# Filling a dispatch table in HBM: one 528-byte row written many times, or runs of sixteen rows, and before or after ScalarE's first copy

## The chip, the cores and the metric

The kernel runs on one core of a Trainium2 chip. The metric is the device time of one execution in microseconds (us). It was run three times: 1276.5 us is the median, 1275.42 and 1278.27 us are the ends. The engines are TensorE (PE), VectorE (DVE), ScalarE (ACT), GpSimd (POOL) and SyncE (SP). DMAs are issued by SP, ACT and POOL; all of them run on the core's 16 DMA engines.

## What is computed

One decoder layer over x of shape 64 x 64 x 128 in fp32 (4096 tokens of 128 numbers). Cut to what matters:

```
x = layernorm(x + delta_rule_attention(x))    # q, k, v projections, 4-tap convolutions, recurrence over 64 steps
x = layernorm(x + gated_expert_mlp(x))        # 8 experts, weights and choices given as inputs
x = layernorm(x + ffn_block(x))               # attention, then top-2 of 8 experts
```

The last part sends every token to two of eight experts. The kernel deals the tokens into a table in HBM, one region per expert, and works through blocks of 256 rows of it. Rows of a block that no token fills must hold an "empty row": zeros, and in column 128 the number 4 x 4096, which later marks the row as one to skip.

## The kernel before, in words

The program is a row of stages; each is a block of instruction streams, one per engine, which meet at its end. The ones that matter here, with their times in the trace:

- weights_stage (0 to 23 us): weights are loaded by SP, small columns by ACT; PE transposes the weights; POOL builds constants, among them `empty_row`, one empty row of 132 floats in each of 128 partitions (L223, L225).
- project_stage (23 to 174 us): eight groups of 512 tokens. SP loads x (`load`, L329; two buffers `xs`; the load of group g+2 waits until group g has been transposed, L336). PE transposes the group (`turn`, L346), ACT copies the transposed group from PSUM (`copy_x`, L373), PE multiplies it with four weight matrices (L357), ACT writes `pad` and `conv` from each product (L380, L382), DVE does the convolution taps (L422) and ACT and DVE the gates of v.
- scale_stage (174 to 231 us): norms of q and k, scaling; at its head ACT issues four loads of `pick_w` and `pick_e` (L478); SP stores k and q to HBM and loads them back replicated.
- delta_stage (231 to 426 us): the recurrence. Then the output projection, the gated expert layer, the attention (in which POOL scatters rows into the table, from about 800 us on) and the expert layer of the FFN, until 1275 us.

The table `slots_scr` has 34816 rows of 132 floats (528 bytes), 18.38 MB in all. In the kernel before, ACT fills it at the head of project_stage, before its first `copy_x`: 16 DMAs, each of 2176 rows, whose source is the one row of a partition read 17 times (`to_broadcast`). The order of work on ACT is the order in which the code is written: nothing behind a DMA instruction of ACT starts until ACT has issued it. The semaphore `blank` counts the landings; POOL waits for it in the attention stage (L1462), before it scatters the first tokens.

Of the kernel before, what the change touches and what calls it, by code (L numbers as in the profile page):

```python
# [35 lines left out]
P = 128  # L36
B, S, D = 64, 64, 128
# [22 lines left out]
MOST = NTOK // BS  # L60
XROWS = NE * NTOK + (NB - 2 * MOST) * BS + BS
XCOLS = D + 4
BLANKS = 16
NOWHERE = 4.0 * NTOK
LOWEST = -3.0e38

# [23 lines left out]
def dram_ap(t, offset, dims):  # L90

    return bass.AP(tensor=t.tensor, offset=offset, ap=[list(d) for d in dims])

def decoder_layer(nc, a, out):
    with ExitStack() as whole:
        def keep(name, shape, dt=F32):
            return whole.enter_context(nc.sbuf_tensor(name, shape, dt))

        def sem(name):  # L100
            return whole.enter_context(nc.semaphore(name))

        w = {
            "ident": keep("ident", [P, P]),
            "headsel": keep("headsel", [P, H]),
            "halfpow": keep("halfpow", [P, TILES * H]),
            "wT": keep("wT", [P, 4, P]),
            "wbT": keep("wbT", [P, H, HD]),
            "pinT": keep("pinT", [P, XE * XC, P]),
            "poutT": keep("poutT", [P, XE * XC, P]),  # L110
            "cols": keep("cols", [P, NCOL]),
            "taps": keep("taps", [P, 3, TAPS]),
            "bo_row": keep("bo_row", [P, D]),
        }
        scr = {n: nc.dram_tensor(n, shape, F32, kind="Internal").ap()
               for n, shape in (("k_scr", [P, NTOK]), ("q_scr", [P, NTOK]), ("gate_scr", [XE, NTOK]),
                                ("slots_scr", [XROWS, XCOLS]), ("mixed_scr", [2 * NTOK, D]))}
        for name, shape in (("ones", [P, P]), ("before", [P, P]), ("rank", [P, NE]), ("region", [P, NE]),
                            ("empty_row", [P, XCOLS])):
            w[name] = keep(name, shape)  # L120
        w["row_made"], w["blank"] = sem("row_made"), sem("blank")
        w["idle_dve"], w["idle_pool"] = keep("idle_dve", [P, 1]), keep("idle_pool", [P, 4])
        w["ln_sems"] = [sem(f"ln_{what}") for what in ("stats_done", "mean_done", "var_done", "rstd_done")]
        w["ln_stages"] = 0
        weights_stage(nc, a, w, sem)

        w["gates_stored"], w["all_gates"] = sem("gates_stored"), 2 * 16 * GATE_TURNS
        w["bT"] = keep("bT", [P, S, B])
        with ExitStack() as early:
            for name, shape in (("vT", [P, S, B]),  # L130
                                ("kT", [P, S, B]), ("qT", [P, S, B])):
                w[name] = early.enter_context(nc.sbuf_tensor(name, shape, F32))
            project_stage(nc, a, w, scr, sem)

            for name in ("krep", "qrep"):
                w[name] = [early.enter_context(nc.sbuf_tensor(f"{name}{i}", [P, HD, CH, B], F32)) for i in range(2)]
            w["stored"] = [sem(f"kq_stored{c}") for c in range(NCH)]
            w["kq_in"] = [sem("kq_in0"), sem("kq_in1")]

            w["pick_w"] = early.enter_context(nc.sbuf_tensor("pick_w", [P, B // 2, S], F32))  # L140
            w["pick_e"] = early.enter_context(nc.sbuf_tensor("pick_e", [P, B // 2, S], I32))
            w["picks_in"] = sem("picks_in")
            scale_stage(nc, a, w, scr, sem)
            delta_stage(nc, a, w, scr, sem)
        w["x1"] = keep("x1", [P, G * TILES, D])
        w["x2"] = keep("x2", [P, G * TILES, D])
        w["stats"] = keep("stats", [P, G * TILES, 6])
        with ExitStack() as middle:
            w["x1T"] = middle.enter_context(nc.sbuf_tensor("x1T", [P, NTOK], F32))
            mix_in_stage(nc, a, w, sem)  # L150
            xattn_stage(nc, w, scr, sem)

        for name in ("w1_hi", "w1_lo"):
            w[name] = keep(name, [P, NE * FC, P], F32R)
        w["margin"] = keep("margin", [P, G * TILES])
        w["totals"] = keep("totals", [P, NE])
        w["w1"] = [w["pinT"], w["poutT"]]
        w["w2"] = w["bT"][:].rearrange("p t b -> p (t b)")
        w["experts_in"] = sem("experts_in")
        w["dealt"] = [sem("dealt0"), sem("dealt1")]  # L160
        attend_stage(nc, a, w, scr, sem)
        moe_stage(nc, a, w, scr, out, sem)

def weights_stage(nc, a, w, sem):
# [3 lines left out]
    with ExitStack() as ctx:  # L169
# [43 lines left out]
        @block.gpsimd  # L213
        def _(pool):
            ident, headsel = w["ident"], w["headsel"]
            nc.gpsimd.memset(ident[:], 0.0).then_inc(made, 1)
            nc.gpsimd.memset(headsel[:], 1.0).then_inc(made, 1)
            nc.gpsimd.memset(w["halfpow"][:], -0.5).then_inc(set_up, 1)
            nc.gpsimd.memset(w["ones"][:], 1.0).then_inc(made, 1)
            for e in range(NE):  # L220
                nc.gpsimd.memset(w["rank"][:, e:e + 1], float(NE - e))
                nc.gpsimd.memset(w["region"][:, e:e + 1], float(e * NTOK))
            nc.gpsimd.memset(w["empty_row"][:], 0.0).then_inc(made, 1)  # L223
            pool.wait_ge(made, 4)
            nc.gpsimd.memset(w["empty_row"][:, D:D + 1], NOWHERE).then_inc(w["row_made"], 1)  # L225
            nc.gpsimd.affine_select(out=w["before"][:], in_=w["ones"][:], compare_op=ALU.is_gt, fill=0.0, base=0,
                                    pattern=[[1, P]], channel_multiplier=-1).then_inc(w["row_made"], 1)
            nc.gpsimd.affine_select(out=ident[:], in_=ident[:], compare_op=ALU.not_equal, fill=1.0, base=0,
                                    pattern=[[-1, P]], channel_multiplier=1).then_inc(set_up, 1)

            nc.gpsimd.affine_select(out=headsel[:], in_=headsel[:], compare_op=ALU.is_ge, fill=0.0, base=0,
                                    pattern=[[-HD, H]], channel_multiplier=1).then_inc(made, 1)
            pool.wait_ge(made, 5)
            nc.gpsimd.affine_select(out=headsel[:], in_=headsel[:], compare_op=ALU.is_ge, fill=0.0, base=HD - 1,
                                    pattern=[[HD, H]], channel_multiplier=-1).then_inc(set_up, 1)
# [59 lines left out]
    return isinstance(g, int) and g >= G - 2  # L295

def project_stage(nc, a, w, scr, sem):

# [7 lines left out]
    with ExitStack() as ctx:  # L308
# [17 lines left out]
        @block.sync  # L326
        def _(sp):
            def load(g, j):
                sp.dma_start(xs[j][:], x[bass.ds(g * GT, GT), :].rearrange("(n p) d -> p n d", p=P)  # L329
                             ).then_inc(x_in[j], 16)  # L330
            load(0, 0)
            load(1, 1)
            with sp.Fori(0, G // 2 - 1) as it:
                for j in range(2):
                    g = it * 2 + j
                    sp.wait_ge(x_turned, g + 1)  # L336
                    load(g + 2, j)

        @block.tensor
        def _(pe):  # L340
# [24 lines left out]
        def _(act):  # L365
# [4 lines left out]
            def copy_x(x, j):  # L370

                act.wait_ge(x_turned, x + 1)
                nc.scalar.activation(xT[j][:], ps_t[j][:], ACT.Identity).then_inc(xT_ready, 1)  # L373
# [16 lines left out]
                if not first(g):  # L390
                    silu_gate(g - 1, 1 - j)
            act.sem_inc(first_tap, 3)
            act.wait_ge(w["row_made"], 2)
            rows = XROWS // BLANKS
            for i in range(BLANKS):
                dst = dram_ap(scr["slots_scr"], i * rows * XCOLS, [[rows // P * XCOLS, P], [XCOLS, rows // P], [1, XCOLS]])
                act.dma_start(dst, w["empty_row"][:].unsqueeze(1).to_broadcast([P, rows // P, XCOLS])).then_inc(w["blank"], 16)
            act.wait_ge(zeroed, 2)
            copy_x(0, 0)
            all_groups(act, group)  # L400
            silu_gate(G - 1, 1)

# [169 lines left out]
def delta_stage(nc, a, w, scr, sem):  # L572
# [14 lines left out]
    with ExitStack() as ctx:  # L587
# [93 lines left out]
        def _(pool):  # L681
# [9 lines left out]
            for t in range(S):  # L691
# [8 lines left out]
                if t % 2:  # L700
                    e, turn = t // 2 % XE, t // TURN
                    part = pick_w[:, turn * PT:(turn + 1) * PT, :].rearrange("p n s -> p (n s)")
                    if t == 1:
                        pool.wait_ge(picks_in, 64)
                    pool.wait_ge(hit, t // 2 + 1)
                    nc.gpsimd.tensor_tensor(wsel[e % 2][:], wsel[e % 2][:], part, ALU.mult).then_inc(weighed, 1)  # L706

        @block.vector
        def _(dve):
# [542 lines left out]
def attend_stage(nc, a, w, scr, sem):  # L1252
# [28 lines left out]
    with ExitStack() as ctx:  # L1281
# [77 lines left out]
        def _(pool):  # L1359
# [94 lines left out]
            for j in range(2):  # L1454
                for c, t in enumerate((hh[j], hx[j])):
# [3 lines left out]
                    pool.wait_ge(numbered, 6 * j + 3 * c + 2)  # L1459
                    nc.gpsimd.tensor_copy(t[:, :, D:D + 1].rearrange("p n o -> p (n o)"), start[:, c, :]).then_inc(numbered, 1)  # L1460
                    pool.wait_ge(numbered, 6 * j + 3 * c + 3)
            pool.wait_ge(w["blank"], BLANKS * 16)  # L1462
            twin(0)
            routing_groups(group)
            output(G - 1, 1)
# [761 lines left out]
```

## Time and profile before

| | before |
|---|---|
| median of 3 runs | 1276.5 us |
| profiled execution, its time | 1277.25 us |
| its span (first to last instruction) | 1275.5 us |
| PE busy, share of the span | 847.8 us, 66% |
| DVE busy | 812.6 us, 64% |
| POOL busy | 556.0 us, 44% |
| ACT busy | 496.9 us, 39% |
| HBM read, written | 73.67 MB, 34.24 MB |
| mean granted TensorE clock | 0.783 of full speed |

Read it by stages: the busy shares are means over stages with different limits.
### The profile page before, as it was taken

Reading aid. Unit: us, or ns where it says so; the run is one execution under the profiler, and the core shown is the slowest. Engines: PE = TensorE matmul, PEld = TensorE weight load, DVE = VectorE, ACT = ScalarE, POOL = GpSimd, SP = SyncE. Lnnn points to the kernel's source line nnn. Section 1 sums busy time; section 2 is a strip of 40 time slices with the busy share of each in tenths; the row PEclk is TensorE's granted clock in tenths of the full one; section 3 lists DMA queues with packets and bytes.
Section 4 is the critical chain, followed back from the end, with each engine's and each line's share of the span. In section 5 each row is a group of like instructions: output and inputs, shape, how many; then the busy total and the mean of one; then the engine's idle time right before and its main releaser. Section 6 shows DMA issues by size and latency. Waiting matters only on the chain. (4 is left out here: it accounts for less than half of the span.)

```text
span 1275.5 us, 16412 instructions
## 1 busy us (share of the span) xinstructions
PE 847.8 (66%) x4314; PEld 678.2 (53%) x4314; DVE 812.6 (64%) x2185; ACT 496.9 (39%) x932; POOL 556.0 (44%) x663
## 2 busy tenths in 40 slices
PE   2004639367666774998998279889888721999910
PEld 2002329133333563877776068778777721999910
DVE  1004946899999365788887456866677532555556
ACT  1005745354545332444443045443444201666600
POOL 0000003565766345777776320344344371566631
PEclk9557855587787755999999579788889755999965
DMA  5998037568562116434530400000000011222232
GB/s 135 212 210 146 17 66 227 169 177 203 150 206 60 34 34 115 83 67 91 98 74 1 145 1 1 1 18 17 16 14 14 15 34 55 60 79 74 66 116 82
DMA packets 116570, 107.89 MB, mean 85 GB/s; under 512 B 18640, under 2 KB 86147, under 8 KB 116496
## 3 DMA queue, kind: packets, MB, share of 16 engines
q1 hardware_dynamic: 65312, 77.80, 23.4%
q10 hardware_dynamic: 46640, 20.69, 9.4%
q0 software_dynamic: 4544, 8.54, 2.0%
q8 instruction: 31, 0.51, 0.2%
q14 instruction: 43, 0.35, 0.1%
HBM read 73.67 MB, written 34.24 MB: 85 GB/s over the span
## 5 line engine op out<-in xcount | busy, mean ns | idle before, releaser
L1226 POOL TENSOR_TENSOR xa_hid_lo<-xa_hid,xa_hid_hi 128x512 fp32r<-128x512 f32 x96 | 134.4, 1416 | 53.3 <-ACT xa_hid_hi L1156 53.1
L1156 ACT ACTIVATE xa_hid_hi<-xa_hid 128x512 fp32r<-128x512 f32 x128 | 79.9, 632 | 118.6 <-DVE xa_hid L1193 118.5
L1193 DVE SCALAR_TENSOR_TENSOR xa_hid<-xa_ps_h,xa_gates 128x512 f32<-128x512 f32 x128 | 85.3, 685 | 38.2 <-PE xa_ps_h L1101 29.9
L698 POOL TENSOR_TENSOR qs<-state,qrep 128x512 f32<-128x512 f32 x64 | 80.7, 1271 | 65.5 <-PE ps_o L751 36.9
L535 POOL TENSOR_TENSOR vT<-vT,sc_rb 128x512 f32 (+1 forms) x8 | 12.9, 1610 | 192.3 <-DVE sc_rb L551 192.3
L422 DVE SCALAR_TENSOR_TENSOR conv<-pad,taps,conv 128x512 f32<-128x512 f32 x56 | 38.5, 748 | 89.8 <-ACT conv L382 89.8
L2021 POOL DMA_INDIRECT mixed_scr<-mo_y,mo_where x78 | 76.8, 985 | 42.2 <-POOL mo_where L2018 30.3
L357 PE MATMUL ps_p<-xT,wT 128*128 128x512 f32 x48 | 31.4, 806 | 95.9 <-ACT xT L373 95.9
L762 PE MATMUL ps_g<-wsel,esel 128*16 128x512 f32 x64 | 42.9, 760 | 72.3 <-POOL wsel L706 72.3
L751 PE MATMUL ps_o<-qs,ident 128*128 128x256 f32 x256 | 85.7, 494 | 0.0
L751 PEld LDWEIGHTS ps_o<-qs,ident 128*128 128x128 f32 x256 | 60.1, 246 | 45.3 <-issue 33.5
L1533 PEld LDWEIGHTS at_ps_c<-at_vx,at_pT 128*128 128x128 f32 x512 | 69.1, 210 | 26.0 <-DVE at_cx L1798 21.2
L1533 PE MATMUL at_ps_c<-at_vx,at_pT 128*128 128x36 f32 x512 | 70.8, 291 | 14.6 <-DVE at_cx L1798 13.9
L1514 PE MATMUL at_ps_s<-at_kx,at_qx 128*128 128x256 f32 x256 | 77.8, 458 | 0.8 <-DVE at_prob L1782 0.8
L656 ACT ACTIVATE state<-ps_state 128x256 f32<-128x256 f32 x128 | 42.3, 381 | 91.7 <-DVE ps_work L721 89.3
L2099 ACT ACTIVATE mo_gel<-mo_ps_h,mo_b 128x256 f32<-128x256 f32 x156 | 61.3, 473 | 39.4 <-PE mo_ps_h L2053 39.4
L2062 PE MATMUL mo_ps_y<-bT,mo_gel 128*128 x624 | 76.0, 275 | 0.0
L2062 PEld LDWEIGHTS mo_ps_y<-bT,mo_gel 128*128 128x128 f32 x624 | 73.0, 192 | 0.0
L1669 ACT ACTIVATE at_pT<-at_ps_p 128x512 f32<-128x512 f32 x64 | 35.0, 594 | 88.5 <-PE at_ps_p L1524 88.5
L357 PEld LDWEIGHTS ps_p<-xT,wT 128*128 128x128 f32 x48 | 11.0, 243 | 109.3 <-ACT xT L373 83.6
L1780 DVE TENSOR_REDUCE at_top<-at_ps_s 128x16 f32<-128x1024 f32 x32 | 39.2, 1224 | 41.5 <-PE at_ps_s L1514 41.0
L814 POOL TENSOR_TENSOR at_ln_rstd<-at_ln_var,halfpow 128x4 f32<-128x4 f32 x8 | 8.4, 1044 | 128.7 <-DVE at_ln_var L808 128.7
(278 smaller groups left out, 2486.0 us busy)
## 6 DMA issues: line engine op xcount, KB each, us to landing
slots_scr<-empty_row ACTq DMA_DIRECT2D x16, 1122.0 KB, 17.6
krep<-k_scr SPq DMA_DIRECT2D x64, 256.0 KB, 4.4
qrep<-q_scr SPq DMA_DIRECT2D x64, 256.0 KB, 6.6
xa_gates<-gate_scr SPq DMA_DIRECT2D x8, 2048.0 KB, 14.9
mo_rows<-slots_scr SPq DMA_DIRECT2D x39, 132.0 KB, 2.3
mo_mixed<-mixed_scr SPq DMA_DIRECT2D x8, 512.0 KB, 4.2
xs<-in_x_dram SPq DMA_DIRECT2D x8, 256.0 KB, 2.8
k_scr<-kT SPq DMA_DIRECT2D x8, 256.0 KB, 9.8
```

Source lines behind the costliest of these rows:

```text
L357: nc.tensor.matmul(ps_p[i][:].rearrange("p b s -> p (b s)"), lhsT, xT[j][:], start=True, stop=True).then_inc(proj_done, 1)
L698: nc.gpsimd.tensor_tensor(qs[hc % 2][:, :, t % HC, :], kept[t % 2][:], qrep[c % 2][:, :, t % CH, :], ALU.mult).then_inc(qs_made, 1)
L751: last = nc.tensor.matmul(ps_o[hc % 2][:, 0:HC * B], w["ident"][:], qs[hc % 2][:, i, :, :].rearrange("p t b -> p (t b)"), start=(i == 0), ...
L762: nc.tensor.matmul(ps_g[:], esel[:, e, :, :].rearrange("p b e -> p (b e)"), wsel[e % 2][:], start=(e == 0), stop=(e == XE - 1)).then_inc(g ...
L1156: nc.scalar.activation(hid_hi[m % NS][:], hid[m % NB][:], ACT.Identity).then_inc(high, 1)
L1193: nc.vector.scalar_tensor_tensor(out=hid[m % NB][:], in0=ps_h[m % NB][:], scalar=0.0, in1=gates[j][:, m // XC, :], op0=ALU.max, op1=ALU.mu ...
L1226: nc.gpsimd.tensor_tensor(hid_lo[m % NS][:], hid[m % NB][:], hid_hi[m % NS][:].bitcast(F32), ALU.subtract).then_inc(low_pool, 1)
L1514: last = nc.tensor.matmul(ps_s[u % 2][:, b * 2 + hp, :, :].rearrange("p r s -> p (r s)"), qx[j][:, u * UB + b, 2 * hp:2 * hp + 2, :].rearr ...
L1533: last = nc.tensor.matmul(mix[:, b * 2 + rp, :, hp, :, :].rearrange("p x h d -> p x (h d)"), pT[b][:, rp * 2 + hp, :], vx[j][:, (u * UB + ...
L2021: nc.gpsimd.indirect_dma_start(out=scr["mixed_scr"][:, :], out_offset=bass.IndirectOffsetOnAxis(ap=where[j % YR][:, n:n + 1], axis=0), in_ ...
L2062: last = nc.tensor.matmul(ps_y[j % 2][:, n * P:(n + 1) * P], gel[j % 2][:, c, n * P:(n + 1) * P], w["w2"][:, bass.ds((e * FC + c) * D, D)] ...
L2099: nc.scalar.activation(gel[j % 2][:, c, :], ps_h[c][:, 0:BS], ACT.Gelu_apprx_tanh, bias=b1[:, bass.ds(expert * FC + c, 1)]).then_inc(gelue ...
```

## The change

The source becomes a tile `empty_rows` of sixteen empty rows side by side in each partition (8448 bytes), made by POOL at the head of project_stage and held through the early stages. The table is filled by 17 DMAs, each of 128 runs of 8448 bytes, contiguous on both sides, in place of 16 DMAs of 2176 runs of 528 bytes. ACT issues them behind `copy_x(0, 0)`, all in one go, ahead of the rest of group 0. POOL's wait for the landings moves from the attention stage to the end of its part of delta_stage.

```diff
-BLANKS = 16
+WIDE = 16
+BLANKS = XROWS // (P * WIDE)
...
-            nc.gpsimd.memset(w["empty_row"][:], 0.0).then_inc(made, 1)
-            pool.wait_ge(made, 4)
-            nc.gpsimd.memset(w["empty_row"][:, D:D + 1], NOWHERE).then_inc(w["row_made"], 1)
+            pool.wait_ge(made, 3)
...
+def blank_rows(eng, w, scr, i):
+
+    dst = dram_ap(scr["slots_scr"], i * P * WIDE * XCOLS, [[WIDE * XCOLS, P], [1, WIDE * XCOLS]])
+    eng.dma_start(dst, w["empty_rows"][:].rearrange("p n c -> p (n c)")).then_inc(w["blank"], 16)
...
+        @block.gpsimd
+        def _(pool):
+            nc.gpsimd.memset(w["empty_rows"][:], 0.0).then_inc(w["row_made"], 1)
+            pool.wait_ge(w["row_made"], 1)
+            nc.gpsimd.memset(w["empty_rows"][:, :, D:D + 1], NOWHERE).then_inc(w["row_made"], 1)
...
             act.sem_inc(first_tap, 3)
-            act.wait_ge(w["row_made"], 2)
-            rows = XROWS // BLANKS
-            for i in range(BLANKS):
-                dst = dram_ap(scr["slots_scr"], i * rows * XCOLS, [[rows // P * XCOLS, P], [XCOLS, rows // P], [1, XCOLS]])
-                act.dma_start(dst, w["empty_row"][:].unsqueeze(1).to_broadcast([P, rows // P, XCOLS])).then_inc(w["blank"], 16)
             act.wait_ge(zeroed, 2)
             copy_x(0, 0)
+            act.wait_ge(w["row_made"], 2)
+            for i in range(BLANKS):
+                blank_rows(act, w, scr, i)
             all_groups(act, group)
...
                     nc.gpsimd.tensor_tensor(wsel[e % 2][:], wsel[e % 2][:], part, ALU.mult).then_inc(weighed, 1)
+            pool.wait_ge(w["blank"], BLANKS * 16)
...
-            pool.wait_ge(w["blank"], BLANKS * 16)
             twin(0)
```

This is ACT's order at the head of project_stage before; `xT<-ps_t` is `copy_x`, and `pad` and `conv` are what ACT writes for group 0.

```order
23 L364 UNCONDITIONAL_BRANCH
24 L397 DMA slots_scr<-empty_row 2176x1x132 x16
25 L373 ACTIVATE xT<-ps_t 128x512
26 L380 ACTIVATE pad<-ps_p,cols 128x8x64
27 L382 ACTIVATE conv<-ps_p,cols,taps 128x512
```

And now:

```order
23 L374 UNCONDITIONAL_BRANCH
24 L383 ACTIVATE xT<-ps_t 128x512
25 L299 DMA slots_scr<-empty_rows 128x2112 x17
26 L390 ACTIVATE pad<-ps_p,cols 128x8x64
27 L392 ACTIVATE conv<-ps_p,cols,taps 128x512
```

The DMAs have moved behind the first copy and stay ahead of everything else that ACT does in group 0; their shape is now 128 runs of 2112 floats.

On POOL, at the head of project_stage (L343 is its start), the two memsets of the wide tile are new; the 128x132 and 128x1 memsets of `empty_row` are gone from the stage before.

```order
31 L169 UNCONDITIONAL_BRANCH
32 L343 UNCONDITIONAL_BRANCH
33 L345 MEMSET empty_rows 128x2112
34 L347 MEMSET empty_rows 128x16
35 L312 UNCONDITIONAL_BRANCH
```

POOL had nothing to do in this stage before. PE, DVE and SP have the same instructions in the same order as before.

## Rows read from the trace of the kernel before

**Rows 1.** Windows: busy us (and instructions) of each engine, granted clock, DMA share, GB/s.

```profile
24.00:28.00 4.00, 0.76 (x4) 0.42 (x4) 0.00 (x0) 0.00 (x0) 0.00 (x0) 0.85 0.87 246
80.00:100.00 20.00, 0.00 (x0) 0.00 (x0) 0.00 (x0) 0.00 (x0) 0.00 (x0) 0.50 1.24 210
110.00:174.00 64.00, 38.30 (x89) 16.72 (x87) 59.75 (x80) 46.59 (x71) 0.00 (x0) 0.82 0.15 34
174.00:232.00 58.00, 41.25 (x192) 39.98 (x192) 27.52 (x45) 23.86 (x41) 14.99 (x25) 0.50 0.75 208
```

**Rows 2.** Waits, 106 to 175 us: who waited for whom, us in total, times, longest.

```profile
PE ps_p L357 <- ACT xT L373: 95.9, 8, 79.6
DVE conv L422 <- ACT conv L382: 89.8, 9, 86.6
ACT xT L373 <- issue: 83.5, 1, 83.5
```

**Rows 3.** Timeline of the stage's head: start us, us, engine, line, what, count.

```profile
26.38 0.76 PE L346 MATMUL ps_t<-ident,xs 128*128 128x128 f32 x4 [4.20 <-DMA xs<-in_x_dram]
100.57 5.45 ACTq L397 DMA_DIRECT2D slots_scr<-empty_row  x1
106.13 0.60 ACT L373 ACTIVATE xT<-ps_t 128x512 f32<-128x512 f32 x1 [83.50 <-issue]
106.78 5.48 PE L357 MATMUL ps_p<-xT,wT 128*128 128x512 f32 x6 [79.65 <-ACT xT L373]
109.48 0.77 ACT L382 ACTIVATE conv<-ps_p,cols,taps 128x512 f32<-128x512 f32 x1
110.36 0.75 DVE L422 SCALAR_TENSOR_TENSOR conv<-pad,taps,conv 128x512 f32<-128x512 f32 x1 [86.63 <-ACT conv L382]
```

**Rows 4.** Line L397: issue ns, first and last start us, then landing us.

```profile
L397 ACTq DMA_DIRECT2D slots_scr<-empty_row x16: 680/5484/6149, 23.5 to 100.6; - x16
DMA to landing us min/median/max: 9.8/17.6/18.6
```

**Rows 5.** Issue times of other lines, ns min/median/max.

```profile
L478 ACTq DMA_DIRECT2D pick_e<-in_itok_BxS2xS_dram x2: 2042/2142/2242, 177.5 to 179.6; - x2
L1087 SPq DMA_DIRECT2D xa_gates<-gate_scr x8: 372/376/576, 488.7 to 649.6; - x8
L569 SPq DMA_DIRECT2D krep<-k_scr x64: 539/540/1348, 201.2 to 377.7; - x64
```

**Rows 6.** Timeline of SP, 212 to 231 us: runs of 128-run transfers.

```profile
212.82 5.05 SPq L569 DMA_DIRECT2D krep<-k_scr  x8
217.92 5.10 SPq L569 DMA_DIRECT2D qrep<-q_scr  x8
...
228.98 0.69 SPq L466 DMA_DIRECT2D k_scr<-kT  x1
229.71 0.72 SPq L468 DMA_DIRECT2D q_scr<-qT  x1
```

**Rows 7.** Window in which only k and q stores move, columns as in rows 1.

```profile
232.00:236.00 4.00, 0.00 (x0) 0.00 (x0) 4.00 (x16) 1.93 (x4) 1.29 (x14) 0.50 1.05 399
```

**Rows 8.** DMA, 487 to 520 us: packets and issues; last, all eight.

```profile
DMA packets 2080, 4.19 MB, mean 127 GB/s; under 512 B 32, under 2 KB 32, under 8 KB 2080
xa_gates<-gate_scr SPq DMA_DIRECT2D x2, 2048.0 KB, 20.1
...
xa_gates<-gate_scr SPq DMA_DIRECT2D x8, 2048.0 KB, 14.9
```

**Rows 9.** DMA, 23 to 106 us: packets, and the loads of x in it.

```profile
DMA packets 33419, 17.48 MB, mean 211 GB/s; under 512 B 272, under 2 KB 33419, under 8 KB 33419
xs<-in_x_dram SPq DMA_DIRECT2D x3, 256.0 KB, 7.4
```

**Rows 10.** Tile xs: all landings, us.

```profile
DMA to landing us min/median/max: 2.5/2.8/9.4
```

**Rows 11.** Timeline: the third load's issue; transposes of groups 3 to 5.

```profile
27.33 0.39 SPq L329 DMA_DIRECT2D xs<-in_x_dram  x1
...
124.42 0.60 PE L346 MATMUL ps_t<-ident,xs 128*128 128x128 f32 x4
133.81 0.60 PE L346 MATMUL ps_t<-ident,xs 128*128 128x128 f32 x4
139.76 0.60 PE L346 MATMUL ps_t<-ident,xs 128*128 128x128 f32 x4
143.14 0.62 ACT L373 ACTIVATE xT<-ps_t 128x512 f32<-128x512 f32 x1
```

**Rows 12.** Timeline of POOL: the memsets of the empty row.

```profile
1.74 0.21 POOL L223 MEMSET empty_row<- 128x132 f32 x1
2.01 0.10 POOL L225 MEMSET empty_row<- 128x1 f32 x1
```

More of the change, by code:

```diff
@@ L117, in decoder_layer @@
                                 ("slots_scr", [XROWS, XCOLS]), ("mixed_scr", [2 * NTOK, D]))}
-        for name, shape in (("ones", [P, P]), ("before", [P, P]), ("rank", [P, NE]), ("region", [P, NE]),
-                            ("empty_row", [P, XCOLS])):
+        for name, shape in (("ones", [P, P]), ("before", [P, P]), ("rank", [P, NE]), ("region", [P, NE])):
             w[name] = keep(name, shape)
@@ L129, in decoder_layer @@
         with ExitStack() as early:
-            for name, shape in (("vT", [P, S, B]),
+            for name, shape in (("empty_rows", [P, WIDE, XCOLS]), ("vT", [P, S, B]),
                                 ("kT", [P, S, B]), ("qT", [P, S, B])):
@@ L222, in _ @@
                 nc.gpsimd.memset(w["region"][:, e:e + 1], float(e * NTOK))
-            nc.gpsimd.memset(w["empty_row"][:], 0.0).then_inc(made, 1)
-            pool.wait_ge(made, 4)
-            nc.gpsimd.memset(w["empty_row"][:, D:D + 1], NOWHERE).then_inc(w["row_made"], 1)
+            pool.wait_ge(made, 3)
             nc.gpsimd.affine_select(out=w["before"][:], in_=w["ones"][:], compare_op=ALU.is_gt, fill=0.0, base=0,
-                                    pattern=[[1, P]], channel_multiplier=-1).then_inc(w["row_made"], 1)
+                                    pattern=[[1, P]], channel_multiplier=-1).then_inc(made, 1)
             nc.gpsimd.affine_select(out=ident[:], in_=ident[:], compare_op=ALU.not_equal, fill=1.0, base=0,
```

## The prediction

> **What bounds the kernel now.** I read the windows first. From 28 to 106 us no engine computes: in 80 to 100 us all five are at 0.00 while the DMA engines move 210 GB/s [rows 1]. The waits name the holder: PE's projections wait 79.6 us for ACT's copy of x, DVE's taps 86.6 us for ACT's conv, and ACT itself waits 83.5 us for "issue", that is for nothing but its own queue [rows 2]. The timeline closes the chain: the first group of x is transposed at 26.38 + 0.76 = 27.1 us, but `copy_x` starts only at 106.13 us, when the last of the 16 table DMAs has been issued [rows 3]. Their issue takes 5.5 us at the median, the first one 0.68 us [rows 4]: ACT's queue advances at the pace at which the 16 DMA engines drain the transfers. The rest of the stage is DVE's: 59.75 of 64 us busy from 110 to 174 us [rows 1].
>
> So 79 us, 106.13 - 27.1, is what the change can give at most. The next stage needs everything of this one, so what is saved here comes off the end of the program. The sum is made against the profiled execution, 1277.25 us (span 1275.5 and 1.75 around it); the median of the three runs is 0.75 lower.
>
> **Part 1, the copy goes ahead.** `copy_x` starts at about 27.2 us, when the transpose is done, and ends 0.6 later: 27.8 us. PE projects group 0 from there and transposes group 1; at the low clock the six matmuls of three products take 5.48 us [rows 3], so four products and the transpose take some 8 us: done at about 35.5 us, beside ACT's issues.
>
> **Part 2, what ACT's issues cost now.** Is the queue held back by the number of runs, by bytes, or by DMAs? Runs: the old ones have 2176 runs of 528 B, 136 on each of 16 engines; at 17.6 us to landing and one per 5.48 us, 3.2 are out at once, some 435 runs per engine and 3.7 MB [rows 4]. The loads of pick_e, 2048 runs each, also take 2.1 us to issue [rows 5]. Against it, the loads of xa_gates are 2 MB each in 2 KB runs (2080 packets for two of them, 32 of which are semaphore writes [rows 8]) and issue in 0.38 us, two behind each other, 4.2 MB out at once [rows 5, 8]. So bytes alone do not hold the queue, and many short runs do. The 17 new transfers together have 17 x 8 = 136 runs per engine, as many as one old one. The count of DMAs: krep and qrep go out as 16 transfers of 128 runs, 8 in 5.10 us, 0.64 us each [rows 6]; the last stores of k and q come at 0.73 us [rows 6]. I take 0.64: 17 x 0.64 = 10.9 us. Bounds from rows: 0.38 gives 6.5 us, 0.73 gives 12.4 us; and, if bytes hold it after all, the rival below. ACT is free at 27.8 + 10.9 = 38.7 us. It must also find the rows made: a memset of 132 columns took 0.21 us, of one column 0.10 [rows 12], so 2112 columns take about 0.1 + 16 x 0.11 = 1.9 us, and the strided one about 0.1. POOL starts at about 23.5 us and is ready near 25.5, before the copy ends: 0 us, and 1 or 2 us if the memset were twice as long.
>
> **Part 3, group 0 starts earlier.** pad and conv take 0.60 and 0.77 us (conv started 0.6 behind pad), their products are long ready, and DVE starts its first tap at about 38.7 + 1.5 = 40.2 us in place of 110.36 [rows 3]: 70.2 us earlier. In group 0 DVE waited for PE's half-clock products at 1.70 us each; now it gets a pair each 1.4 us, which gives 0.6 us back. Sum of parts 1 to 3: 70.8 us.
>
> **Part 4, the loads of x share the DMA engines with the table.** This is the price of not waiting. The stores alone have been seen at 399 GB/s, in 2 KB runs [rows 7]; the old ones ran at 211 [rows 9], with a fourth of the run length. I take 400 for 8448-byte runs, the nearest row by length; bounds 400 and the 300 that I put halfway down to 211. At 400 the table takes 18.4 / 0.4 = 46 us, from 28 to 74 us, and with x in between to about 77. Groups 3 to 6 of x are loaded in that time. Beside the old transfers, the load issued at 27.33 took 9.4 us, the other end of the landings is 2.5 [rows 10, 11]. The second load, 7.4 us from about 23.9 us [rows 9], landed near 31.3, the third near 36.7: each held its queue for 5.4 us. In 5.4 us at 211 GB/s 1.14 MB move, of which x is 0.26: 0.88 MB of the table per load, some 1660 runs of 528 B beside 512 runs of x, 3.2 to 1 by runs and 3.4 to 1 by bytes. What holds with runs sixteen times longer no row says. If each run of x (32 per engine and load) waits for one long run of 8448 B, which at 400 / 16 = 25 GB/s takes 0.34 us, a load takes 10.8 us and lands 2 us later; if bytes are what is shared, 2.2 us plus its own 2.5; if 3.2 long runs pass per run of x, 35 us. I take the middle one.
>
> The need, shifted by 70.2 us: in the trace groups 3, 4 and 5 are turned at 124.42, 133.81 and 139.76, and the copy behind the last follows only at 143.14, 3.4 us later [rows 11]; now 54, 64, 70 (copy 73). Load 3 is issued at 35.5 and lands at 48. Load 4 goes behind the turn of group 2 at about 48 and lands at 61. Load 5, issued at 55, gets the queue at 59 and lands near 72, 2 us behind the turn and ahead of the copy. Load 6 lands near 80, when it is due. Nothing is late by more than the slack: 0 us, bounds 0 and the rival's price.
>
> **Part 5, the rest.** The first stage loses two memsets that hide behind the weights' load: 0. POOL's wait goes to the end of delta_stage, some 280 us after the last landing: 0; without that cover POOL would wait until the landing at about 77 us, still ahead of any use. PE's clock: the stage ran at 0.82 and the next at 0.50 [rows 1], the fall came while PE had little to do at the end of the stage, and that order of work is the same; I carry 0 for it and 5 us to either side, since later stages begin at another moment of the clock's ups and downs. If the scale stage had the high level, DVE with 27.5 us of its 58 would allow more than 5, but nothing here asks for it.
>
> **Sum.** 1277.25 - 70.8 = 1206.4; on the median's scale 1205.7. For the x loads, whose slack is all but used, I add 1 us: 1207.
>
> **The rivals.**
>
> Late x. The table's long runs keep x out. At 400 GB/s with 3.2 long runs per run of x, load 3 (35.5 + 35) lands at 71 and the rest once the table is drained at 77: the turn of group 3, due at 54 with 3 us of slack, is 14 to 20 us late, which gives 1221 to 1227. At 300 GB/s and one to one, a load takes 14.4 us, load 5 lands at 81 and load 6 at 95 against copies due at 73 and 83: 12 us late, 1219. Both together, 300 GB/s and x locked out until 94: 37 late, 1244. For it: 3.2 to 1 in the only stretch where both queues ran. Against it: the ratio by bytes was 3.4 just as well, and then it is no issue.
>
> ACT is still held. If what may be out at once is 3.7 MB and not a number of runs, ACT is free only when 18.4 - 3.7 = 14.7 MB are gone: 37 us at 400 GB/s, 26 us later than I say, 1233; at 211 GB/s 70 us, 1266. Against it stands 4.2 MB out at once with 0.38 us an issue [rows 5, 8]; for it that this was one pair of loads, not 17 stores. Here too belongs that the change doesn't do what it says, the long run being cut into short ones when the transfer is set up: then ACT is held as now and only the earlier copy is left, about 1274. No data packet in rows 8 and 9 is over 8 KB, so no row shows that a run of 8448 B stays whole.
>
> Slower. The same hold by bytes, with stores so long that they go slower than the short ones. The slowest large transfer in the rows is xa_gates, 2.10 MB in 14.9 us less the 2.5 of a bare landing, 169 GB/s [rows 8, 10]. At that rate 14.7 MB take 87 us, ACT is free at 115 in place of 106 us: 9 us slower, 1286. It decides below 14.7 MB / 78.3 us = 188 GB/s. Against it: both halves of the condition, and the 399 GB/s of stores.
>
> **How the numbers follow.** Forecast (x in time or within a few us) 0.53; late x 0.28; ACT held 0.09; slower 0.03; faster than 1197, by a better clock in the scale stage or issues at 0.38 us, 0.07. A change within 0.2% (2.6 us, what a measurement of this kernel can tell from none) needs the cut runs: 0.02 of the held case. The range reaches from 1197 to 1240: below lies 0.07, above some 0.03 of late x, 0.05 of held and 0.03 of slower, 0.18 in all. Faster is 0.95, same 0.02, slower 0.03.
>
> **What would show it.** Right: 17 issues of about 0.6 us between 28 and 39 us, `copy_x` at 27 us, DVE's first tap near 40, the stage's end near 104 us, table packets above 8 KB at about 400 GB/s until 77 us, x landing in 10 to 15 us without a PE wait for it. Wrong: PE waiting for xs in groups 3 to 6; issues of 2.7 us and more; packets of 528 B; a span from the stage's end to the program's end (1275.5 - 174 = 1101 us before) that has changed by more than 5 us.

## The result, and the profile after

| | before | after |
|---|---|---|
| median | 1275.96 us (4 runs, 1275.12 to 1278.27) | 1220.94 us (4 runs, 1218.5 to 1226.71) |
| ratio after / before | | 0.9573, 95% interval 0.9536 to 0.9609 |
| profiled execution, its span | 1277.25, 1275.5 us | 1218.5, 1216.8 us |
| PE, DVE busy | 847.8, 812.6 us | 840.6, 812.8 us |
| POOL, ACT busy | 556.0, 496.9 us | 559.0, 497.3 us |
| HBM read, written | 73.67, 34.24 MB | 73.67, 34.24 MB |

The kernel became faster by 55 us, or 4.3%. The forecast was 1207 us with a range of 1197 to 1240: the time is in the range and 14 us above the point.

The busy times are nearly the same (PE's is 7 us lower); what fell is time in which every engine waited for ACT's queue. The waits of the changed kernel, 26 to 125 us (who waited for whom: us in total, times, longest), answer to [rows 2]:

```profile
PE ps_p L367 <- ACT xT L383: 35.6, 8, 20.6
...
DVE conv L430 <- ACT conv L392: 31.2, 10, 28.3
ACT pad L390 <- issue: 22.3, 1, 22.3
```

ACT's wait for its own queue is 22.3 us in place of 83.5, and now stands behind the copy. The timeline of the changed kernel's head (start us, us, engine, line, what, count) answers to [rows 3]:

```profile
27.66 0.60 ACT L383 ACTIVATE xT<-ps_t 128x512 f32<-128x512 f32 x1 [4.99 <-PE ps_t L356]
...
27.69 22.86 ACTq L299 DMA_DIRECT2D slots_scr<-empty_rows  x17
28.32 4.92 PE L367 MATMUL ps_p<-xT,wT 128*128 128x512 f32 x6 [0.76 <-ACT xT L383]
33.07 1.02 PE L367 MATMUL ps_p<-xT,wbT 128*128 128x512 f32 x2
33.93 0.60 PE L356 MATMUL ps_t<-ident,xs 128*128 128x128 f32 x4
50.60 0.69 ACT L390 ACTIVATE pad<-ps_p,cols 128x512 f32<-128x512 f32 x1 [22.34 <-issue]
...
52.07 0.75 DVE L430 SCALAR_TENSOR_TENSOR conv<-pad,taps,conv 128x512 f32<-128x512 f32 x1 [28.31 <-ACT conv L392]
```

The 17 issues take 22.86 us. PE has finished group 0 and the transpose of group 1 at 34.5 us and stands until ACT is free. One issue in the plateau, and the line as a whole with its landings (ns min/median/max; us):

```profile
33.71 1.28 ACTq L299 DMA_DIRECT2D slots_scr<-empty_rows  x1
48.34 2.21 ACTq L299 DMA_DIRECT2D slots_scr<-empty_rows  x1
```

```profile
L299 ACTq DMA_DIRECT2D slots_scr<-empty_rows x17: 420/1291/2291, 27.7 to 48.3; - x17
DMA to landing us min/median/max: 4.6/17.6/27.2
```

The first two issues took 0.42 and 0.46 us, the third 0.91, those from the fourth to the fourteenth 1.26 to 1.52, the last three 1.69 to 2.29. ACT is held for 22.9 us where the first start and the last issue of [rows 4] make some 82.6: a little over a quarter. Windows of the changed kernel (columns as in [rows 1]):

```profile
40.00:48.00 8.00, 0.00 (x0) 0.00 (x0) 0.00 (x0) 0.00 (x0) 0.00 (x0) 0.50 1.03 423
60.00:70.00 10.00, 5.71 (x20) 2.65 (x18) 9.23 (x13) 8.14 (x14) 0.00 (x0) 1.00 1.03 429
52.00:116.00 64.00, 34.45 (x80) 15.07 (x80) 59.90 (x80) 46.31 (x70) 0.00 (x0) 0.82 0.40 160
116.00:174.00 58.00, 41.23 (x192) 39.96 (x192) 26.39 (x40) 23.87 (x41) 14.29 (x14) 0.50 0.84 187
```

In the first two windows 423 and 429 GB/s move, nearly all of it the table, where 210 moved before. From 52 to 116 us the stage is DVE's again (59.90 of 64), and the granted clock is 0.82 there and 0.50 in the next stage, as in [rows 1].

Where the 58.7 us of the two spans come from can be read by four moments in each execution: DVE's first tap, ACT's first square in scale_stage, and the first and last of POOL's 64 steps in delta_stage.

| stretch, us | before | changed | changed, another execution | table behind x on SP |
|---|---|---|---|---|
| start to first tap | 110.4 | 52.1 | 52.0 | 31.5 |
| to the first square | 71.5 | 73.0 | 73.2 | 72.9 |
| to POOL's first step | 54.3 | 56.9 | 54.5 | 54.0 |
| to POOL's last step | 180.5 | 180.5 | 180.5 | 180.9 |
| to the end of the span | 858.8 | 854.3 | 859.8 | 860.2 |

(The last two columns are runs of the next section.) The first row carries 58.3 of the 58.7 us. (The profiled execution of the changed kernel was the shortest of its four; by the medians the kernel is 55.0 us faster, some 3 less than its first tap is earlier.) The others add 1.5 and 2.6 and take 4.5 away; the changed kernel itself, run again, does not have the 2.6 and has 5.5 us more in the last row, so these two are the scatter of executions. POOL's steps in the changed kernel and in its other execution, from which two of the moments are read:

```profile
L706 POOL TENSOR_TENSOR qs<-state,qrep x64: 1262/1270/1286, 182.0 to 362.5; 128x512 f32<-128x512 f32 x64
```

```profile
L706 POOL TENSOR_TENSOR qs<-state,qrep x64: 1255/1268/1282, 179.7 to 360.2; 128x512 f32<-128x512 f32 x64
```

### The profile page after: what moved, and what is told of

The parts are those of the page before. It is cut to its first block and busy times, and to the rows that moved or that the text cites. A ratio compares the mean times of both kernels' runs of the same rounds, so it can differ in the third digit from the quotient of the medians.

```text
span 1216.8 us, 16414 instructions
## 1 busy us (share of the span) xinstructions
PE 840.6 (69%) x4314; PEld 673.4 (55%) x4314; DVE 812.8 (67%) x2185; ACT 497.3 (41%) x932; POOL 559.0 (46%) x663
## 3 DMA queue, kind: packets, MB, share of 16 engines
HBM read 73.67 MB, written 34.24 MB: 89 GB/s over the span
## 5 line engine op out<-in xcount | busy, mean ns | idle before, releaser
L706 POOL TENSOR_TENSOR qs<-state,qrep 128x512 f32<-128x512 f32 x64 | 80.8, 1272 | 65.5 <-PE ps_o L760 39.7
L1522 PE MATMUL at_ps_s<-at_kx,at_qx 128*128 128x256 f32 x256 | 74.6, 444 | 0.8 <-DVE at_prob L1790 0.8
L1788 DVE TENSOR_REDUCE at_top<-at_ps_s 128x16 f32<-128x1024 f32 x32 | 39.2, 1224 | 38.5 <-PE at_ps_s L1522 38.0
L1108 PE MATMUL xa_ps_o<-xa_hid_hi,xa_pout 128*128 128x512 f32 x128 | 52.4, 409 | 14.4 <-DVE xa_hid_lo L1207 12.5
L1522 PEld LDWEIGHTS at_ps_s<-at_kx,at_qx 128*128 128x128 f32 x256 | 55.5, 228 | 9.4 <-DVE at_prob L1790 1.2
L1108 PE MATMUL xa_ps_h<-xa_x_hi,xa_pin 128*128 128x512 f32 x128 | 51.8, 405 | 12.4 <-DVE xa_hid L1202 8.8
## 6 DMA issues: line engine op xcount, KB each, us to landing
k_scr<-kT SPq DMA_DIRECT2D x8, 256.0 KB, 10.9
```

Of the source, the lines that this page charges most:

```text
L706: nc.gpsimd.tensor_tensor(qs[hc % 2][:, :, t % HC, :], kept[t % 2][:], qrep[c % 2][:, :, t % CH, :], ALU.mult).then_inc(qs_made, 1)
L1108: nc.tensor.matmul(out, w_hi[:, m, :], o_hi, start=start, stop=False)
L1522: last = nc.tensor.matmul(ps_s[u % 2][:, b * 2 + hp, :, :].rearrange("p r s -> p (r s)"), qx[j][:, u * UB + b, 2 * hp:2 * hp + 2, :].rearr ...
```

## The experiments

My theory after the result: the gain is the shorter hold of ACT alone; the time came out 14 us above the forecast because a middle issue costs 1.3 us and not 0.64. The rivals were that the order is worth something by itself, that the 1.3 us belong to bytes or to runs, that they belong to ACT's queue, and that the loads of x carry a price of their own. The runs of before had medians of 1281 to 1288 us on the chips of this section, so kernels are compared by their ratio to before on the same chip; traces are compared by moments. The wait marked "issue" is ACT's wait for its own queue.

**Only the order.** The copy goes first, and the old transfers follow.

```diff
-            for i in range(BLANKS):
-                blank_rows(act, w, scr, i)
+            rows = XROWS // 16
+            for i in range(16):
+                dst = dram_ap(scr["slots_scr"], i * rows * XCOLS, [[rows // P * XCOLS, P], [XCOLS, rows // P], [1, XCOLS]])
+                act.dma_start(dst, w["empty_rows"][:, 0, :].unsqueeze(1).to_broadcast([P, rows // P, XCOLS])).then_inc(w["blank"], 16)
```

> Only the order of the change: the copy of x goes ahead, and the table is filled by the old 16 transfers of 2176 runs of 528 B each. My theory: what holds ACT is that these many short runs drain at 211 GB/s, 5.5 us a transfer, wherever they stand. ACT issues from 27.8 instead of 23.5 us, is held 82.6 us as before, is free at 110.4, and the first tap of DVE comes 1.5 us behind that, 111.9 in place of 110.36; with 0.6 us won in group 0 the time is about 1 us above before, 1277 to 1279 us. Rival (the early copy is itself worth something, as it lets PE work beside the issues): 1272 to 1275 us.

Measured: 1289.2 us against 1285.8, ratio 1.0021 (0.9993 to 1.0048). In its trace, the issues and ACT's wait for them:

```profile
L409 ACTq DMA_DIRECT2D slots_scr<-empty_rows x16: 613/6173/7308, 28.3 to 112.8; - x16
ACT pad L390 <- issue: 90.4, 1, 90.4
```

The issues took 6.2 us at the median (5.5 in the trace of before), ACT was held 90.4 us and the first tap came at 120.6. The order alone gives nothing; the rival's 1272 to 1275 would be 0.997 to 0.999 and lies under the interval's lower end. My theory's times (1277 to 1279, a hold of 82.6 us, the first tap at 111.9) were too low: the table drained more slowly in this execution, at 190 GB/s between 60 and 80 us where [rows 1] have 210. Before, too, took 1285.8 us on this chip; whether it drained as slowly there no trace shows.

**Only the long runs.** The 17 transfers stand ahead of the copy.

```diff
-            copy_x(0, 0)
             act.wait_ge(w["row_made"], 2)
             for i in range(BLANKS):
                 blank_rows(act, w, scr, i)
+            copy_x(0, 0)
```

> Only the long runs: the 17 transfers of 128 runs of 8448 B stand ahead of the copy of x, as the old ones did. My theory: the whole gain comes from the shorter hold. Issues from 25.5 us (rows made), held 22.9 us, copy at 48.4, first tap 4.2 us later at 52.6, where the changed kernel has 52.07: its time within 2 us of the changed kernel's, 1218 to 1224 us. Rival (the order matters, since PE's half-clock products then stand on the path): 3 us or more above the changed kernel.

Measured: 1224.1 us, ratio 0.9537 (0.9493 to 0.9582). The changed kernel had 0.9573 and, run again, 0.9506: both lie in this interval. In this kernel's trace:

```profile
L299 ACTq DMA_DIRECT2D slots_scr<-empty_rows x17: 361/1288/2166, 25.2 to 44.8; - x17
ACT xT L383 <- issue: 24.8, 1, 24.8
```

Issues began at 25.2, the copy at 47.1 and the first tap at 51.3 us, a little ahead of the 52.07 of the changed kernel; the last tap began at 114.2 against 113.2, since PE now waited 3.0 us for x of a later group in place of 0.4. With the order of before and the long runs the whole gain is there, and with the new order and the short runs none of it.

**One transfer.** The table as 17 x 128 long runs in one DMA.

```diff
-            for i in range(BLANKS):
-                blank_rows(act, w, scr, i)
+            blank_rows(act, w, scr, 0, BLANKS)
...
+    dst = dram_ap(scr["slots_scr"], at * P * WIDE * XCOLS, [[reps * WIDE * XCOLS, P], [WIDE * XCOLS, reps], [1, WIDE * XCOLS]])
+    src = w["empty_rows"][:].rearrange("p n c -> p (n c)").unsqueeze(1).to_broadcast([P, reps, WIDE * XCOLS])
```

> The table in one transfer of 17 x 128 runs of 8448 B, behind the first copy. Theory A (an issue waits for the work of the issues before it, so a single one costs what a first one costs): 0.4 to 0.7 us, ACT free at 28.5, first tap of DVE at 32, 20 us earlier than in the changed kernel; the loads of x then come 10 to 15 us after their issue and the copies of groups 4 to 6 are some 6 us late: profiled time about 1205, and PE waits for xs for 5 to 10 us in all. Theory B (the 22.9 us are the time to make 2176 descriptors, whoever asks): one issue of 20 us or more, or the same hold, time as the changed kernel, 1218 to 1224. Theory C (x is served in turn per run, and a backlog of one transfer makes no difference): as A without the late x, 1199.

Measured: 1214.0 us, ratio 0.9451 (0.9413 to 0.9489). The trace of this kernel, line of the issue with its landing, and the waits for x from 30 to 110 us:

```profile
L300 ACTq DMA_DIRECT2D slots_scr<-empty_rows x1: 613/613/613, 27.8 to 27.8; - x1
...
DMA to landing us min/median/max: 48.9/48.9/48.9
PE ps_t L357 <- DMA xs<-in_x_dram: 13.6, 3, 5.2
```

2176 long runs are issued in 0.61 us and land 48.9 us later: theory B is gone, and so is C, as x is late. The first tap came at 32.0, 20.1 us earlier, but the last tap began at 103.7 against 113.2: of the 20 us only 9.5 are left, as PE waits 13.6 us for x. Theory A had the mechanism, but 5 to 10 us for this wait and about 1205 us for the time. The loads of x landed after up to 22.6 us. The DMA of this kernel between 45 and 55 us (packets and MB by queue; q10 is ACT's, q1 is SP's) shows how the two queues share:

```profile
q10 hardware_dynamic: 472, 3.99, 94.5%
q1 hardware_dynamic: 471, 0.23, 7.8%
```

One packet of x for one of the table, 512 against 8448 bytes. So a load's 32 runs per engine last for 32 long ones, and a load that finds another in its queue waits for that one's as well. The changed kernel, 43 to 46 us, shows the same:

```profile
q10 hardware_dynamic: 155, 1.17, 92.7%
q1 hardware_dynamic: 157, 0.08, 8.8%
```

The load of x that runs there was issued at 34.7. This is the changed kernel from 34.7 to 39.2:

```profile
q10 hardware_dynamic: 259, 1.92, 101.0%
q1 hardware_dynamic: 15, 0.01, 0.6%
```

Its first packets passed 4.3 us after the issue, and not 1.05 us as where no table moves (the load issued at 125.2 before, for one). So of its 14.7 us to landing some 4 are a wait ahead of the first packet, and 10 are the turns.

**Runs of half the length.** 34 transfers of 128 runs of 4224 B.

```diff
-WIDE = 16
+WIDE = 8
```

> Runs of 8 rows, 4224 B, in 34 transfers of 128 runs, same bytes in all. The middle issues of the changed kernel took 1.3 us each. If that is a cost per transfer or per run (both are the same here): 34 x 1.3 = 42 to 44 us, ACT free near 71, 20 us later than in the changed kernel, about 1238. If it is a cost per byte: 0.65 us each, 22 us in all, ACT free near 50, 1218 to 1224 like the changed kernel. The loads of x wait for runs of half the length and land in 7 to 9 us instead of up to 14.7 in both.

Measured: 1241.7 us, ratio 0.9686 (0.9623 to 0.9749); x landed within 5.8 us, sooner than the 7 to 9 expected. In this kernel's trace:

```profile
L299 ACTq DMA_DIRECT2D slots_scr<-empty_rows x34: 420/1265/1859, 27.4 to 69.1; - x34
DMA to landing us min/median/max: 3.4/6.5/7.8
```

1.27 us per issue with half the bytes: the cost is not per byte. The first tap came at 71.9, 19.8 us later than in the changed kernel, as expected for a cost per transfer or per run. But 0.54 MB take 1.27 us to drain at 425 GB/s too, so the queue might have been held to the drain. The line of the issues that ran between 58 and 66 us speaks against it:

```profile
L299 ACTq DMA_DIRECT2D slots_scr<-empty_rows x7: 1263/1267/1287, 57.4 to 65.2; - x7
DMA to landing us min/median/max: 6.7/6.9/7.7
```

The issues still took 1.27 us, one every 1.30 us, while the transfers landed one every 1.38 us and came ever later behind their issue (6.4 us between 40 and 50 us): ACT issued faster than the engines drained.

**Twice the runs in a transfer.** Nine transfers, eight of 256 long runs, with the same source read twice.

```diff
-            for i in range(BLANKS):
-                blank_rows(act, w, scr, i)
+            for i in range(0, BLANKS, 2):
+                blank_rows(act, w, scr, i, min(2, BLANKS - i))
```

> Nine transfers, eight of 256 runs of 8448 B and one of 128. If the 1.3 us of a middle issue are a cost per transfer: the hold is 2 x 0.45 + 7 x 1.3 = 10 us, ACT free near 38, first tap of DVE 12 us earlier than in the changed kernel, about 1207 with x in time. If they are a cost per run or per byte: 2.6 us each, hold 20 to 22 us, time as the changed kernel, 1218 to 1224. Together with the kernel of 34 transfers this tells the three apart: per transfer (slower there, faster here), per run (slower there, same here), per byte (same in both).

Measured: 1224.2 us, ratio 0.9553 (0.9487 to 0.9619), as the changed kernel. None of the three answers fits as it stood. Four of this kernel's nine issues in its timeline, and the line:

```profile
30.58 1.40 ACTq L300 DMA_DIRECT2D slots_scr<-empty_rows  x1
32.01 1.42 ACTq L300 DMA_DIRECT2D slots_scr<-empty_rows  x1
34.90 4.55 ACTq L300 DMA_DIRECT2D slots_scr<-empty_rows  x1
39.48 5.07 ACTq L300 DMA_DIRECT2D slots_scr<-empty_rows  x1
```

```profile
L300 ACTq DMA_DIRECT2D slots_scr<-empty_rows x9: 613/1420/5072, 27.5 to 44.6; - x9
```

The first three take 0.61, 0.64 and 1.77 us. The fourth to sixth take 1.40 to 1.42 us, hardly more than with half the runs: nearer to a price per transfer than to one per run. The last three take 4.6 to 5.1 us, which is the drain of 2.16 MB at 427 GB/s. So there are two prices: some 1.3 us for an issue while long runs are moving, and, once enough is out, the drain. By the bytes moved until 39.4 us (10.5 us at 430 GB/s, 4.5 MB of 15.1 issued) about 10.6 MB were out then. In the changed kernel the last three issues were longer too, with 17 x 1.08 - 9.3 = 9.1 MB out at 50.5. That is no fixed number of bytes either: before, 3.7 MB were out [rows 4].

**A quarter of the length.** 68 transfers of 128 runs of 2112 B.

```diff
-WIDE = 16
+WIDE = 4
```

> Runs of 4 rows, 2112 B, in 68 transfers of 128 runs, issued by ACT behind the first copy. If a middle issue costs 1.28 us per transfer whatever its bytes: 66 x 1.3 = 86 us of hold, ACT free at 114 us, time near 1282. If the issues of 34 transfers were only held to the drain (0.54 MB at 423 GB/s is 1.28 us as well), 0.64 us each, hold 43 us, time near 1241.

Measured in one run: 1256.3 us, first tap at 81.3 us. The line in this kernel's trace:

```profile
L299 ACTq DMA_DIRECT2D slots_scr<-empty_rows x68: 383/734/1102, 27.9 to 79.1; - x68
DMA to landing us min/median/max: 2.9/3.3/4.5
```

Neither: 0.73 us an issue. That is the pitch of the 2 KB stores of k and q [rows 6]. Two windows of this kernel (columns as in [rows 1]) show whether it is the drain:

```profile
40.00:45.00 5.00, 0.00 (x0) 0.00 (x0) 0.00 (x0) 0.00 (x0) 0.00 (x0) 0.50 1.05 387
60.00:70.00 10.00, 0.00 (x0) 0.00 (x0) 0.00 (x0) 0.00 (x0) 0.00 (x0) 0.50 1.00 355
```

With something of a backlog the engines moved 387 GB/s and a transfer landed every 0.70 us, quicker than the 0.76 us from one issue to the next. The backlog shrank, landings came 3.3 us behind their issue in place of up to 4.5, and from then on 355 GB/s moved, which is what ACT issued. So it isn't the drain, close to it as it lies. The price of an issue was 0.73 us at 2112 B, 1.27 at 4224, 1.29 at 8448 and 1.41 with twice as many runs at 8448. With 128 runs in a transfer the length of a run and the bytes of a transfer go together, so it stays open which of the two makes 2112 B cheaper.

**The other queue.** The 17 transfers of the changed kernel, issued by SP behind its last load of x. ACT's loop over them is gone in this kernel and in the next two.

```diff
+            sp.wait_ge(w["row_made"], 2)
+            for i in range(BLANKS):
+                blank_rows(sp, w, scr, i)
```

> The same 17 transfers as in the changed kernel, issued by SP in one go behind its last load of x, near 62 us. If the 1.3 us of a middle issue belong to ACT's queue (SP issued 128-run transfers every 0.64 us in the trace of before): 0.5 to 0.7 us each on SP. If they belong to the transfers, however issued: 1.3 us each, 22 us in all. ACT is not held: first tap of DVE at 31.5. The loads of pick_w and pick_e, due at 95 us, then meet the end of the table (62 + 43 = 105 us), and ACT's issue of them may take 5 to 10 us longer: time 1202 to 1213.

Measured in one run: 1214.4 us. The line in this kernel's trace:

```profile
L299 SPq DMA_DIRECT2D slots_scr<-empty_rows x17: 372/1243/1276, 64.7 to 83.4; - x17
DMA to landing us min/median/max: 5.1/16.9/29.4
```

1.24 us on SP as well: the price belongs to the transfers and not to ACT. ACT is free, the first tap is at 31.4 and the last at 92.3, and then some 13.6 us go:

```profile
ACT sc_sq L491 <- issue: 24.1, 1, 24.1
```

ACT stands 24.1 us at the loads of pick_w and pick_e (10.5 in the changed kernel), whose short runs share the engines with the table until 113 us. I had 5 to 10 us for this, and the time is 1 us above my range.

**The table in delta_stage.** SP issues it between the loads of krep and qrep.

```diff
+            sp.wait_ge(w["row_made"], 2)
+            blank_rows(sp, w, scr, 0, 2)
             with sp.Fori(1, NIT) as it:
...
                     load_replicated(sp, w, scr, column, cb)
+                blank_rows(sp, w, scr, it * 5 - 3, 5)
```

> The table leaves the projection stage: SP issues it in delta_stage, two lots of sixteen rows per partition at its head and five behind each of the three pairs of loads of krep and qrep, where the DMA engines stood still for some 12 us of every 24. ACT has no table transfer. Theory: ACT copies x at 27.7, the first tap of DVE comes 4.2 us later at 31.9, 78.5 us ahead of before, and nothing competes with x: 1277 - 78.5 = about 1199. Rival 1: the table delays the loads of krep and qrep, DVE waits for them, 1203 to 1215. Rival 2: the stages behind lose what this one wins by a worse clock: above 1203 with no wait for krep.

Measured: 1211.5 us, ratio 0.9436 (0.9368 to 0.9504), rival 1. The first tap is at 31.4 and the last at 92.3, but POOL's 64 steps take 186.0 us in place of 180.5, and their first one comes 59.1 us behind the first square in place of 54 to 57. The waits of this kernel from 158 to 350 us name the cost inside the stage:

```profile
DVE ps_work L731 <- DMA qrep<-q_scr: 5.3, 2, 3.0
```

A load of qrep that has five long runs per partition ahead of it in its own queue comes up to 3 us late: the portion was larger than the gap. Of the longer way to the first step, where the two lots at the stage's head lie, no run shows the cause.

**The table behind the loads of x, in their own queue.** What the runs point to: few transfers, no queue of a computing engine, and nothing beside x.

```diff
                     load(g + 2, j)
+                    blank_rows(sp, w, scr, it * 4 + 2 * j, 2)
+            blank_rows(sp, w, scr, 12, 5)
```

> The table goes to SP, in the projection stage: behind each load of x of groups 2 to 7 a transfer of 2 x 128 long runs (5 us of DMA time at 430 GB/s, where the next load of x comes 5 to 10 us later), and one of 5 x 128 behind the last. Theory: what cost the changed kernel its time is ACT's queue alone; here ACT copies at 27.2, the first tap of DVE is at 31.5, x lands within 8 us and nobody waits for it, the taps end near 92.5 as with the table in delta_stage, and delta_stage is left in peace (its 64 steps of POOL from the first to the last in 180.5 us): 1200 to 1206 us, against 1277 to 1286 of before. Rival 1: two transfers in one queue collide as two queues did, x late by 5 us or more, 1207 to 1213. Rival 2: the stages behind give the gain back, as in the runs so far they began up to 3 us later behind the taps than before: 1205 to 1210 with no wait for x.

Measured: 1200.5 us, ratio 0.9305 (0.9256 to 0.9354), the fastest of all. From this kernel's trace: its issues, the landings of x, and the windows of the stage.

```profile
L300 SPq DMA_DIRECT2D slots_scr<-empty_rows x7: 558/588/1198, 28.0 to 65.5; - x7
```

```profile
DMA to landing us min/median/max: 2.6/3.0/4.3
```

```profile
30.00:50.00 20.00, 14.85 (x37) 6.63 (x36) 16.83 (x24) 17.72 (x27) 0.00 (x0) 0.86 0.92 361
50.00:78.00 28.00, 20.33 (x47) 8.94 (x45) 27.32 (x38) 20.72 (x34) 0.00 (x0) 0.82 0.84 344
```

While the table moves at 344 to 361 GB/s DVE is busy 27.32 of 28 us, x lands within 4.3 us, and no one waits for it after the first group. The first tap is at 31.5, the last at 92.4.

**The changed kernel again,** on the chip that also ran the table behind x, the quarter length and the other queue.

> The changed kernel once more, on the same chip as the others of this set, so that they can be set against it: ratio to before 0.955 to 0.960, with the 22.9 us of issue between 27.7 and 50.6 us again.

Measured: 1223.0 us, ratio 0.9506 (0.9472 to 0.954), a little below what I expected; the issues ran from 27.6 to 50.5. The kernel with the table behind x has 0.9305 / 0.9506 = 0.979 of its time, 22 us less, and 20.5 of these are the earlier first tap.

## Why the prediction was right where it was, and where it missed

- The bound (ACT's queue, 79 us at most): right. 58.3 of the 58.7 us between the two profiled spans are the earlier first tap, and the table behind x gets 78.9 of the 79.
- Part 1, the copy at 27.2 and PE done at 35.5: measured 27.66 and 34.5. The step is right but worth nothing with these issues: the order alone has the ratio 1.0021, and the long runs alone give as much as the change.
- Part 2, the issues, is the step that failed, by its size: 17 x 0.64 = 10.9 us was 22.9, above my upper bound from rows (12.4). These 12 us are nearly all of the 14 by which the time lies above the point: the first tap came at 52.07 and not at 40.2. The time is in the range because the range was wide, not because this term was right. That 3.7 MB would not hold the queue was right: ACT was free with some 9 MB still out. But I took the pitch of 2 KB runs for runs of 8 KB. In the runs it is 0.73 us at 2112 B and 1.27 to 1.41 us at 4224 B and more, on ACT and SP alike, and the last three issues cost up to 2.3. No row of before had a transfer of runs that long behind another, and the upper bound should have allowed for that; 17 x 1.3 would have been 22 us. The memsets were ready at 25.5, as said.
- Part 3: the tap came 1.47 us after ACT was free, as said. Of the 0.6 us in group 0 little shows: from first to last tap it took 61.1 us in place of 61.3.
- Part 4, one run of x for one long run of the table: right by count (155 to 157 packets, 472 to 471). The windows show 423 to 429 GB/s, near the 400 taken. A load landed after 14.7 us where the sum had 12.8, as it had no term for the 4.3 us ahead of the first packet. PE waited 0.4 us for x. That nothing was late is partly luck, because part 2 was wrong: with ACT free at 28 us, as in the run with one transfer, the same sharing cost 11 us of the taps (last tap at 103.7, against 92.4 where the table stays out of x's way). Had ACT been free at 38.7 some of that would likely have been due; no run shows how much.
- By the Trainium skill, page "DMA: Bandwidth & Descriptors", section "Queues, rings and completion order", each DMA engine takes the queues it has work for in turn, a packet at a time. The traces agree: 155 packets to 157 and 472 to 471, nearly all of them a single run.
- Part 5: POOL's wait cost nothing, and the clock levels stayed (0.82 and 0.50). From ACT's first load of pick_w to the end of the span it took 1100.9 us, 1101.1 before. The stretch up to the first square grew by 1.5 us in the changed kernel; ACT's idle time at the pick loads was 8.8 us before and 10.5 after. Every kernel with the wide tile has 10.5 to 10.9, also the one whose table moves later (but for the one whose table was moving at that point), so it is not the traffic of the table; what it is stays open.
- Of the rivals, "ACT is still held" is what happened to a part: not until 3.7 MB are left, but by a price per issue. It ended at 1221 and not at 1233. Late x and slower did not come true.

## What to carry to other kernels

DMAs on a computing engine's queue cost that engine the issue of each. The first two were cheap here (0.4 to 0.6 us), and with runs of 4 KB and more in flight the later ones took 1.3 us each: count issues, and make one transfer of many runs rather than many of few. A bulk transfer in one queue took one packet for each packet of another, so its long runs starved the short loads. It went best in the same queue behind them, in portions that are gone before the next load is due; the portions of five runs per partition between the loads of krep and qrep were too large. When a price is taken from a row, ask whether the row's run length is that of the change, and stretch the bound if it isn't.

## What the hardware showed that I had not expected

- An issue of 128 runs, transfers moving: 0.73 us at 2112 B, 1.27 us at 4224 B, 1.29 us at 8448 B; 1.41 us with 256 runs of 8448 B. What in the machine sets this is open. From 4224 B on it did not go by bytes, these issues were not held to the drain, and SP had nearly the same as ACT (1.24 us at 8448 B).
- 2176 runs of 8448 B in one transfer were issued in 0.61 us.
- A run of 8448 B was one packet. Such runs moved at 423 to 429 GB/s, x included; runs of 528 B at 210.
- With the long runs of one queue moving, the first packet of a short load in the other passed 4.3 us after the issue, in place of 1.05.
